# A graph attention layer on one core: the one-hot comparison in four instructions, two small ones moved

### What is the reference?

```python
h = _layer_norm(x, ln1_w)
xl = (h @ lin_l_w.T + lin_l_b).reshape(n, h_heads, c)
xr = (h @ lin_r_w.T + lin_r_b).reshape(n, h_heads, c)
e = (edge_attr @ lin_edge_w.T).reshape(-1, h_heads, c)
z = leaky_relu(xl[src] + xr[dst] + e, 0.2)
logits = einsum('ehc,hc->eh', z, att)
num = exp(logits - segment_max(logits, dst)[dst])
alpha = num / segment_sum(num, dst)[dst]
x = x + segment_sum(xl[src] * alpha[..., None], dst) + attn_bias
x = x + relu(_layer_norm(x, ln2_w) @ fc_w.T) @ proj_w.T
# around it: layernorm(x_in + the above)
```

### Which lines change?

The comparison becomes four instructions over 32 nodes each: one before and one after `times_att(w, 1)`, one behind `pen`, one behind the first `bn_stats`. The row differences (`runf`) move from between the two steps of `rden` to behind `leaky(w, 2)`, the run marks (`vs`) from behind `accs` to behind `add_xl(w, j, 3)`. TensorE and ScalarE wait for all four pieces.

```diff
                 if p:
-                    pe.wait_ge(v_m, done(w, 0))
+                    pe.wait_ge(v_m, done(w, 0, 4, 4))
...
                 if a:
-                    act.wait_ge(v_m, done(w, 1))
+                    act.wait_ge(v_m, done(w, 1, 4, 4))
...
+            def one_hot(w, j, n, part):
+
+                if part == 0:
+                    dve.wait_ge(a_dl, done(w, 0))
+                k = P // 4
+                V.tensor_tensor(m16[:, j, part * k:(part + 1) * k], dl[:, n].unsqueeze(1).broadcast_to([P, k, CW]),
+                                node_no[:, part * k:(part + 1) * k], ALU.is_equal).then_inc(v_m, 1)
...
+                if p:
+                    one_hot(w, j, n, 0)
                 if a:
                     times_att(w, 1)
                 if p:
-                    dve.wait_ge(a_dl, done(w, 0))
-                    V.tensor_tensor(m16[:, j], dl[:, n].unsqueeze(1).broadcast_to([P, P, CW]), node_no[:],
-                                    ALU.is_equal).then_inc(v_m, 1)
+                    one_hot(w, j, n, 1)
                 if c:
...
                     V.tensor_tensor(accs[:, u, 0:AW], tmpa[:], aggr, ALU.add).then_inc(v_acc, 1)
-                if p:
-                    dve.wait_ge(idx_loaded[j], in_slot(r, j, 0, UN, 32))
-                    V.tensor_tensor(vs[:, j, :, H], edg[:, j, 1, 0:CH], edg[:, j, 2, 0:CH], ALU.not_equal).then_inc(v_last, 1)
                 if c:
                     dve.wait_ge(v_acc, done(w, 3))
                     V.tensor_scalar(rden[:, 0], accs[:, u, HC:AW:MS], 1e-30, None, ALU.max).then_inc(v_den, 1)
-                if p:
-                    V.tensor_tensor(runf[0:CH * H, n, 1:P], drow[0:CH * H, j, 0:P - 1], drow[0:CH * H, j, 1:P],
-                                    ALU.subtract).then_inc(v_diff, 1)
...
                     V.tensor_scalar(pen[:], ch_cand[:, :, H], -1.0, BIG, ALU.add, ALU.mult).then_inc(v_pen, 1)
+                if p:
+                    one_hot(w, j, n, 2)
...
                     V.bn_stats(st2[:, 0], x1[:, u]).then_inc(v_st, 1)
+                if p:
+                    one_hot(w, j, n, 3)
                 if a:
                     leaky(w, 2)
+                if p:
+                    dve.wait_ge(idx_loaded[j], in_slot(r, j, 0, UN, 32))
+                    V.tensor_tensor(runf[0:CH * H, n, 1:P], drow[0:CH * H, j, 0:P - 1], drow[0:CH * H, j, 1:P],
+                                    ALU.subtract).then_inc(v_diff, 1)
...
                 if a:
                     add_xl(w, j, 3)
+                if p:
+                    V.tensor_tensor(vs[:, j, :, H], edg[:, j, 1, 0:CH], edg[:, j, 2, 0:CH], ALU.not_equal).then_inc(v_last, 1)
+                if a:
                     logits(w, j, 0)
```

### What did one profiled run look like?

One profiled execution on the slowest core, in us unless ns is written; L12 is line 12 of the kernel. 1 busy time (PEld: TensorE's weight loads), 2 busy tenths in 40 slices (PEclk: granted clock), 3 DMA queues, 4 the chain that ended last, 5 costly groups with the idle time before them and its releaser, 6 DMA issues.

```text
span 2244.0 us, 63113 instructions
## 1 busy us (share of the span) xinstructions
PE 1927.1 (86%) x20579; PEld 1875.6 (84%) x20579; DVE 1808.3 (81%) x5179; ACT 1426.2 (64%) x3190; POOL 1637.6 (73%) x1644
## 2 busy tenths in 40 slices
PE   4637989899898998989888889989989899888896
PEld 3437988899898998989888889989989899888886
DVE  6926878888787887888878788878878788888785
ACT  3624766766676666667666676666666666676663
POOL 3667777777777777777777777777777777777770
PEclk9968999999999999999999999999999999999997
DMA  4743444443333433333434344343434333334340
GB/s 126 229 138 115 118 118 117 130 121 117 115 117 115 118 117 116 116 115 116 117 115 118 113 130 122 116 116 117 118 113 116 116 116 116 115 117 124 109 109 8
DMA packets 169331, 264.32 MB, mean 118 GB/s; under 512 B 52304, under 2 KB 125392, under 8 KB 169296
## 3 DMA queue, kind: packets, MB, share of 16 engines
q1 hardware_dynamic: 119120, 161.02, 23.1%
q0 software_dynamic: 50176, 102.86, 16.7%
HBM read 240.18 MB, written 23.56 MB: 118 GB/s over the span
## 4 chain that ended last, share of the span: by engine, by line
PE 35%; POOL 24%; issue 23%; ACT 9%; DMA 4%; DVE 3%; ACTq 0%; SPq 0%; POOLq 0%; DVEq 0%
POOL gx L420 23%; PE pag L496 10%; PE pz L473 7%; PE pz L475 6%; PE pz L482 5%; DMA gx<-xl_tab,edg 3%; ACT mt L670 3%; PE pnd L512 3%; PE pmt L490 2%; ACT zr L619 1%; ACT off L631 1%; PE pch L570 1%; POOL pres L406 1%; ACT rs L628 1%; ACT neg L625 1%
## 5 line engine op out<-in xcount | busy, mean ns | idle before, releaser
L420 POOL DMA_INDIRECT gx<-xl_tab,edg x1568 | 1569.5, 1001 | 484.7 <-issue 477.6
L473 PE MATMUL pz<-w_e,ea 128*128 128x128 f32 x3136 | 594.6, 290 | 56.4 <-DMA gx<-xl_tab,edg 33.6
L473 PEld LDWEIGHTS pz<-w_e,ea 128*128 128x128 f32 x3136 | 474.9, 201 | 58.3 <-issue 57.9
L660 ACT ACTIVATE m<-m 128x1792 f32<-128x1792 bf16 x112 | 394.4, 3522 | 165.2 <-PE pag L496 165.2
L475 PE MATMUL pz<-gx,ident 128*128 128x128 f32 x2240 | 457.8, 288 | 0.0
L496 PE MATMUL pag<-msg,m 128*128 128x136 f32 x3136 | 390.4, 282 | 2.2 <-DVE msg L952 2.2
L795 DVE SCALAR_TENSOR_TENSOR zl<-pz,zr 128x512 f32<-128x512 f32 x336 | 198.9, 592 | 237.2 <-ACT zr L619 220.6
L496 PEld LDWEIGHTS pag<-msg,m 128*128 128x128 f32 x3136 | 376.3, 192 | 2.4 <-DVE msg L952 2.3
L475 PEld LDWEIGHTS pz<-gx,ident 128*128 128x128 f32 x2240 | 363.5, 204 | 0.0
L482 PE MATMUL pz<-xrw,mt 128*128 128x128 bf16 x4704 | 353.2, 226 | 0.0
L482 PEld LDWEIGHTS pz<-xrw,mt 128*128 128x128 bf16 x4704 | 318.6, 102 | 6.8
(11 more groups left out here) (137 smaller groups left out, 2856.2 us busy)
## 6 DMA issues: line engine op xcount, KB each, us to landing
ea<-ea_t_in SPq DMA_DIRECT2D x112, 896.0 KB
gx<-xl_tab,edg POOLq DMA_INDIRECT x1568
xrw<-xr_tab SPq DMA_DIRECT2D x112, 96.0 KB
xr_tab<-pxr SPq DMA_DIRECT2D x33, 288.0 KB, 2.1
xw<-x_in SPq DMA_DIRECT2D x112, 64.0 KB
out_rows<-ob SPq DMA_DIRECT2D x112, 64.0 KB
px<-x_in SPq DMA_DIRECT2D x33, 192.0 KB, 2.4
xl_tab<-pf SPq DMA_DIRECT2D x33, 192.0 KB, 2.6
```

What stands on the lines that cost most here:

```text
L420: pool.indirect_dma_start(out=gx[:, j, c, :], out_offset=None, in_=xl_tab, in_offset=bass.IndirectOffsetOnAxis(ap=edg[:, j, 0, c:c + 1], a ...
L473: pe.matmul(pz[:, q % 2, k], ea[:, (j - 1) % 2, (c0 + k) * P:(c0 + k + 1) * P], w_e[:], start=k == 0, stop=False)
L660: nc.scalar.activation(m32[:, i], m16[:, (j - 1) % UN].rearrange("p n c -> p c n")[:, 0:CH], ACT.Copy).then_inc(a_m32, 1)
```

### What were the times without the change?

| | |
|---|---|
| time, median of 3 | 2222.58 us |
| time of the profiled execution | 2245.76 us |
| its span | 2244.0 us |
| mean granted TensorE clock | 0.953 |
| PE / DVE / ACT / POOL busy | 86% / 81% / 64% / 73% |
| one-hot comparison L842, VectorE | 112 x 1085 ns |
| gathers L420, GpSimd | 1568 x 1001 ns, 484.7 us idle before them |
| copy to f32 L660, ScalarE | 112 x 3522 ns |

### What did the forecast say?

The prediction took the loop through the `mt` copy to set most items, with gathers close behind, and summed 2222.6 + 47 (later scaling) - 33 (gather waits) = 2237 us, range 2200 to 2264.

### Did it help?

Run time went up by 1.6%.

The changed kernel takes 2262.46 us (median of 8 runs, 2259.87 to 2263.40) where the kernel before takes 2225.11 us on the same chip (8 runs): a ratio of 1.0163, 95% interval [1.0151, 1.0176], 37 us slower. On another chip it was 2258.21 against 2222.18 us, 1.0166 [1.0150, 1.0183].

A forecast was written before the change was run, and what follows sets the result against it.

The forecast's parts named there:

- the loop through TensorE and ScalarE's copy to `mt`: TensorE's one-hot transposes wait for ScalarE's first copy to `mt`, 112 times, 194.9 us; claimed to set most items.
- 0.43 us an item, 47 us in all: Row differences and their scaling ahead of L625: claimed to delay it and the `mt` copy 0.43 us in 110 items.
- at most the 33.6 us: TensorE's 13 waits for GpSimd's gathers, 33.6 us in all, claimed as the limit of what shorter gather stalls give back.
- the forecast's 33 us: Gain subtracted for GpSimd's gathers, their stalls claimed to fall from roughly 0.7 to 0.2 us an item.
- the sum: Whole kernel: 2222.6 us plus 47 for the later scaling minus 33 for the gather waits, claimed to give 2237 us.
- a chance of getting faster: Fewer TensorE pauses could leave its clock high for longer; no size of its own, faster by over 0.5%: 0.2.

### Why was the prediction right in direction and wrong in size?

The forecast was 2237 us, 12 to 14 us slower than before. It came out 37 us slower (2225.1 to 2262.5, ratio 1.0163 [1.0151, 1.0176]).

**The main cause of the measured outcome** is the move of the row differences behind the third leaky step, ahead of the mean and variance of the first norm. With that alone undone and the four pieces kept, the kernel takes 2196.6 us instead of 2258.2 to 2262.5: the move costs 62 to 66 us (60 us on one and the same chip, with the pieces one after the other), and the rest of the change gains. With the move alone, the kernel before became 26 us slower (2251.4 to 2277.8).

**That the loop through TensorE and ScalarE's copy to `mt` sets most items (the 112 passes of the loop), and that the row differences lengthen it:** right. TensorE's wait for that copy went from 194.9 to 230.2 us over 112 items, and back to 194.7 with the row differences put back.

**That this costs 0.43 us an item, 47 us in all:** too much. It was 0.32 us, 17.47 to 17.79 us for an item at full clock, or 35 us. The durations of the row differences and of their scaling had been counted in full, one behind the other. But the mean and variance start only 0.20 us behind the start of the row differences, and L625, the first step of the norm on ScalarE, starts 0.21 us behind the start of the scaling, which takes 0.31 us. With the scaling moved out of the way the item is 17.67 us: 0.20 us is VectorE's order, 0.12 ScalarE's.

**That shorter holds on the gathers give back at most the 33.6 us that TensorE waited for them:** the mechanism was right, the bound was not one. Gathers went from 1001 to 958 ns and TensorE's waits for them to none. In the profiled run of the kernel before, 11 of 98 items had such a wait, and each was 5.2 us longer than an item at full clock (22.73 against 17.49), because on top of a wait of up to 3 us the granted clock was at its lower level for 6.8 us, from within the wait on. About 1.6 us of the 5.2 stay in most of them: without the waits 22 of 98 items had a slow stretch, where before it was 13 and the 11 with a wait. Measured against the kernel before, the four pieces, with the row differences in place and the run marks moved, gained 55 us where that kernel took 2251 us; set one after the other, which takes the same time (2198 us), they gained 24 us where it took 2222 us. That the forecast's 33 us lies between the two is luck: the gain depends on how long TensorE waits for gathers on the chip at hand, and a single profile does not tell that.

**The step that failed is the sum, which had no term for TensorE's clock behind a longer pause.** The text named the clock only as a chance of getting faster, when pauses at gathers go. What happened is the opposite: the pause of TensorE before the second transpose of an item, where it waits for the copy to `mt`, grew from 1.55 to 1.87 us, and the items in which the granted clock then fell to 1.2 GHz for 3.4 us went from 22 of 98 (row differences in place) to 39 of 98. Each costs 1.6 us more: 27 us for the 98, on top of the 35 us. Together they are the 62 us. In every kernel the count goes with the pause:

| kernel | mean pause | items of 98 with the lower clock |
|---|---|---|
| pause filled with matmuls | 1.02 us | none but the 3 with a pause of over 6 us |
| row differences in place, pieces apart or together | 1.55 us | 22 and 22 |
| before | 1.55 us | 24, 11 of them with a wait for a gather |
| changed, scaling moved behind | 1.75 us | 33 |
| before, row differences moved | 1.86 us | 37, 7 of them with a wait for a gather |
| changed | 1.87 us | 39 in each of two profiles |

That it hangs on the pause and not on the length of the item is shown by the filler: with 16 needless matmuls in the pause the items at full clock stay at 17.80 us, none of 98 has the slow stretch of 1.6 us, and the kernel takes 2223 us instead of 2258 on the same chip. The filled kernel has a cost of its own, scattered times and three pauses of over 6 us in which the queue of instructions was loading; why it loads there is not explained.

The Trainium skill, page "TensorE: Matmul & The Clock Gate", section "HAM oscillation — how this bites in real kernels", describes matmul bursts that restart at the low clock after waits for DMA. The waits for gathers here agree (clock 0.50 behind a wait of 2.99 us), and these traces show the same, in some items, behind pauses of under 2 us in which TensorE waits for ScalarE.

The sum as it should have read: 2225 - 24 to 28 (the gathers and what follows their waits) + 35 (the loop) + 27 to 31 (slow stretches: 17 more in 98 items, or 19 in all 112, at 1.6 us) = 2259 to 2267 us. It is worked out afterwards from the runs and is no forecast.

### What carries over to other kernels?

Before an instruction is moved "out of the way", look at what the engines behind it wait for in the new place: the row differences held nobody up in their old place, and in the new one they stand ahead of an instruction that ScalarE, and TensorE behind it, wait for. Price a longer pause of TensorE by the clock it may lose behind it as well as by its length: count the items of the trace by length and see what stands ahead of the long ones. And try the parts of a bundled change apart: here one part was worth 24 to 55 us and another took 62 to 66 us away.

### What did the runs show of the hardware?

- A comparison of two bf16 SBUF inputs (a `tensor_tensor`) holds an indirect gather of GpSimd. In the kernel before, gathers that began 0.0, 0.16 and 0.42 us after the start of the 1.08 us comparison took 1.90, 1.75 and 1.48 us, so each ended about 0.82 us after the comparison did. Those that began 0.03 us ahead of it took 0.95 us, and the comparison then 1.09 to 1.10; within 0.02 us of its start it went either way. The Trainium skill, page "SBUF — State Buffer", section "Who interferes with whom", says that an instruction of VectorE with two SBUF inputs contends with a GpSimd instruction that reads SBUF, and that the order of issue decides which of the two is blocked; the trace agrees.
- The length of an instruction is not what holds a gather. The multiplication of `gx` by a tile in PSUM (`pdx`) has one SBUF input, takes 2.02 us, and the gathers that begin within it take 0.96 us at most:

```profile
1218.99 2.02 DVE L952 TENSOR_TENSOR msg<-gx,pdx 128x1792 f32<-128x1792 f32 x1
...
1219.19 0.95 POOL L420 DMA_INDIRECT gx<-xl_tab,edg  x1 [0.30 <-issue]
```

- Four instructions of a quarter each, back to back, hold a gather that starts with them as long as one instruction would: 2.08 us against 1.29 us of pieces. A gather that starts 0.1 to 0.2 us later is let in after the first piece.
- Cutting the comparison in four costs 0.38 us a piece where it stands among others, 1.51 us instead of 1.08, and 1.29 us back to back. VectorE idles 1.37 us for ScalarE ahead of the third leaky step, so there is room for it; no run takes its price apart from the gain of the gathers.
- TensorE's granted clock fell to 1.2 GHz behind pauses of 1.87 us in 39 of 98 items, of 1.75 us in 33, of 1.55 us in 22, and in none when 1 us of the longest pause was filled.
- The kernel before, whose TensorE waits for gathers, took 2222, 2225 and 2251 us on three chips. The two kernels with four pieces and the row differences in place, without such waits, took 2197 and 2198 us, and the changed one 2258 and 2262, on two chips each.
